# A graph layer's edge table: edges sorted by node within each partition, and column slices of at most 160 tiles

### What does this kernel compute?

```python
h   = relu(layernorm(x))                       # x: (50000, 128)
agg = segment_sum(edge_attr, src, 50000)       # edge_attr: (25000, 128)
z   = concat([h, agg], -1)                     # (50000, 256)
z   = silu(z @ W1 + b1)                        # W1: (256, 256)
z   = z @ W2 + b2                              # W2: (256, 128)
z   = layernorm(z) * gamma + beta
out = x + (z + h)
```

### What was edited?

Each partition now holds 200 whole edges (125 partitions of 200; the other three hold a node number outside the graph). VectorE makes a key of node and column for each edge and sorts the 200 keys of its partition in falling order, eight at a time: a maximum instruction writes the eight largest, and a replacement strikes them out. The sorting of the next 16 columns is spread between the steps of the present ones. Node and column are unpacked from the sorted keys. In sorted order column n of all partitions holds nodes from a narrow range, so each column works on a slice of the tiles (`WINDOWS[n]`, at most 160 of 392): tile one-hot, three matmuls and ranking are that wide. Ranks are all read by ScalarE. The slot one-hots are made one column at a time, each by two instructions that compare and multiply. The two words of the table hold the edge and node in other fields. An edge outside its slice would be missing from the table; the total of the table's excess then sends the kernel on its spill path.

```diff
-BATCH = 7
-SLOT_COLUMNS = 12
-UNROLL = 4 * BATCH
-LAG_TABLE = 2 * BATCH
-DVE_RANKS = (2, 9, 16)
+SORTED = 8
+UNROLL = 40
+LAG_SLOT = 8
+LAG_TABLE = 10
+WINDOW_SPREAD = 4.0
+WINDOW_MARGIN = 10.0
...
-    EC = -(-edges // P)
+    EC = next(n for n in range(-(-edges // P), edges + 1) if edges % n == 0 and n % SORTED == 0)
...
+    def window(n):
+
+        middle = (n + 0.5) / EC
+        reach = WINDOW_SPREAD * math.sqrt(middle * (1.0 - middle) / EC) + WINDOW_MARGIN / EC
+        first = max(0.0, 1.0 - middle - reach) * nodes
+        final = min(1.0, 1.0 - middle + reach) * (nodes - 1)
+        return slice(int(first) // BLOCK * TILES, (int(final) // BLOCK + 1) * TILES)
+
+    WINDOWS = [window(n) for n in range(EC)]
+    WIDEST = max(w.stop - w.start for w in WINDOWS)
+    SORTS = [slice(0, SORTED)] + [slice(n, n + 2 * SORTED) for n in range(SORTED, EC, 2 * SORTED)]
...
             def rank_of(column):
 
-                if column.number() in DVE_COLUMNS:
-                    return
                 s = column.ring(STREAMS)
                 act.wait_ge(counted, column.number(1, 1))
-                nc.scalar.activation(junk_rank[:, s, :], counts[s][:, 0:NT], ACT.Relu, bias=neg_big[:],
+                nc.scalar.activation(junk_rank[:, s, width(column)], counts[s][:, WINDOWS[column.number()]], ACT.Relu,
+                                     bias=neg_big[:],
                                      accum_out=rank[:, bass.ds(column.number(), 1)]).then_inc(ranked, 1)
...
-                    pe.wait_ge(slot_hot, batch_number(late.number()) + 1)
-                    nc.tensor.matmul(table[late.ring(PAIRS)][:, 0:NT],
+                    pe.wait_ge(slot_hot, late.number(1, 1))
+                    nc.tensor.matmul(table[late.ring(PAIRS)][:, WINDOWS[late.number()]],
                                      hot_slot[:, late.ring(UNROLL)].rearrange("p w r -> p (w r)"),
-                                     hot_tile[:, late.ring(UNROLL), :], **add).then_inc(slot_free, 1)
+                                     hot_tile[:, late.ring(UNROLL), width(late)], **add).then_inc(slot_free, 1)
...
+            nc.vector.scalar_tensor_tensor(out=keys[:], in0=srci[:], scalar=float(1 << COLUMN_BITS), in1=column_no[:],
+                                           op0=ALU.mult, op1=ALU.add).then_inc(sort_step, 1)
+
+            def largest(n):
+
+                dve.wait_ge(sort_step, 2 * n + 1)
+                nc.vector.max(out=top[:, n * SORTED:(n + 1) * SORTED], in_=keys[:]).then_inc(sort_step, 1)
+
+            def strike(n):
+
+                dve.wait_ge(sort_step, 2 * n + 2)
+                nc.vector.match_replace(out=keys[:], in_to_replace=top[:, n * SORTED:(n + 1) * SORTED],
+                                        in_values=keys[:], imm_value=-1.0).then_inc(sort_step, 1)
+
+            def field(dst, at, s1, o1, s2, o2):
+
+                return nc.vector.tensor_scalar(out=dst[:, at], in0=top_i[:, at], scalar1=s1, scalar2=s2, op0=o1, op1=o2)
+
+            def as_integers(at, number):
+
+                dve.wait_ge(sort_step, 2 * (at.stop // SORTED))
+                nc.vector.tensor_copy(top_i[:, at], top[:, at]).then_inc(unpacked, 1)
...
+            def word_fields(at, number):
+
+                field(column_of, at, (1 << COLUMN_BITS) - 1, band, None, ALU.bypass)
+                field(node_low, at, 3 + COLUMN_BITS, shr, 7, band)
+                field(node_high, at, 6 + COLUMN_BITS, shr, 15, band).then_inc(fields_made, 1)
...
+            def sort_ahead(column):
+
+                here = sort_group(column)
+                place = column.number() - SORTS[here].start
+                if here + 1 < len(SORTS):
+                    if place == 0:
+                        largest(2 * here + 1)
+                    elif place == 1:
+                        strike(2 * here + 1)
+                    elif place == 2:
+                        largest(2 * here + 2)
+                    elif place == 3:
+                        as_integers(SORTS[here + 1], here + 1)
+                    elif place == 4:
+                        tile_fields(SORTS[here + 1], here + 1)
+                    elif place == 5:
+                        tiles(SORTS[here + 1], here + 1)
+                    elif place == 6 and here + 2 < len(SORTS):
+                        strike(2 * here + 2)
+                if place == 6:
+                    word_fields(SORTS[here], here)
+                elif place == 7:
+                    words_of(SORTS[here], here)
...
-                nc.vector.tensor_tensor(
-                    out=is_slot[:, 0:many], in0=iota_slot[:, place % STREAMS:place % STREAMS + many],
-                    in1=rank[:, columns].unsqueeze(2).to_broadcast([P, many, CAP]),
-                    op=ALU.is_equal).then_inc(slot_step, 1)
-                if ranking is not None:
-                    rank_of(ranking)
-                dve.wait_ge(slot_step, number + 1)
-                nc.vector.tensor_tensor(
-                    out=hot_slot[:, place:place + many],
-                    in0=is_slot[:, 0:many].unsqueeze(2).to_broadcast([P, many, 2, CAP]),
-                    in1=word[:, columns, :].unsqueeze(3).to_broadcast([P, many, 2, CAP]),
-                    op=ALU.mult).then_inc(slot_hot, 1)
+                dve.wait_ge(words_ready, sort_group(column) + 1)
+                dve.wait_ge(ranked, column.number(1, 1))
+                n = column.number()
+                for w in range(2):
+                    done = nc.vector.tensor_scalar(out=hot_slot[:, column.ring(UNROLL), w],
+                                                   in0=iota_slot[:, column.ring(STREAMS) // PAIRS],
+                                                   scalar1=rank[:, n:n + 1], scalar2=word[w][:, n:n + 1],
+                                                   op0=ALU.is_equal, op1=ALU.mult)
+                done.then_inc(slot_hot, 1)
 
             def column_step(column):
                 if column.exists(EC):
+                    sort_ahead(column)
+                    if column.number() == SORTS[sort_group(column)].start:
+                        dve.wait_ge(unpacked, 3 * sort_group(column) + 3)
 
                     dve.wait_ge(slot_free, column.number(1, 1))
-                    nc.vector.tensor_scalar(out=hot_tile[:, column.ring(UNROLL), :], in0=iota_tile[:],
+                    nc.vector.tensor_scalar(out=hot_tile[:, column.ring(UNROLL), width(column)],
+                                            in0=iota_tile[:, WINDOWS[column.number()]],
                                             scalar1=tile_of[:, bass.ds(column.number(), 1)], scalar2=None,
                                             op0=ALU.is_equal).then_inc(tile_hot, 1)
...
+                late = column.plus(-LAG_SLOT)
+                if late.exists(EC):
+                    one_hot_slots(late)
```

More of the change, by code:

```diff
@@ L1 @@
+import math
 from contextlib import ExitStack
@@ L27 @@
 BIG = 128.0
-BATCH = 7
-SLOT_COLUMNS = 12
-UNROLL = 4 * BATCH
-LAG_TABLE = 2 * BATCH
-DVE_RANKS = (2, 9, 16)
-LAG_DVE_RANK = 4
-DVE_RANKS_FRONT = (2, 5, 8, 11)
-DVE_RANK_END = 193
+SORTED = 8
[4 more added lines that the diff above has]
+WINDOW_MARGIN = 10.0
 RAMP = 3
-BATCH_END = 4
 RSQRT_SEED = 0x5F3759DF
 CUBIC = 0.375 ** 0.5
-OUTSIDE = 1 << 20
+OUTSIDE = (1 << 16) - 1
+COLUMN_BITS = 8
 class Item:
@@ L117, in gnn_layer @@
     LAST_SMALLS = 9
-    assert all((place + LAG_DVE_RANK) % BATCH == BATCH - 1 for place in DVE_RANKS)
-    assert EC - BATCH + BATCH_END == DVE_RANK_END and NT % (BATCH * TILES) == 0
-    assert FULL % 16 and FULL > 16 and REST
+    assert FULL % 16 and 16 < FULL < P and EC < 1 << COLUMN_BITS and nodes <= OUTSIDE < 1 << 16
     assert EC % UNROLL == 0 and UNROLL % STREAMS == 0 and NT <= 512
+    def window(n):
[7 more added lines that the diff above has]
+    SORTS = [slice(0, SORTED)] + [slice(n, n + 2 * SORTED) for n in range(SORTED, EC, 2 * SORTED)]
+    assert SORTS[-1].stop == EC
     GROUP = max(n for n in range(1, 129) if edges % n == 0)
@@ L145, in gnn_layer @@
         iota_tile = sb("iota_tile", [P, NT], F16)
-        iota_slot = sb("iota_slot", [P, SLOT_COLUMNS, CAP], F16)
+        iota_slot = sb("iota_slot", [P, STREAMS // PAIRS, CAP], F16)
+        own_row = sb("own_row", [P, 1], F32)
         iota_node = sb("iota_node", [P, P], F32)
@@ L150, in gnn_layer @@
         neg_big = sb("neg_big", [P, 1], F32)
-        neg_cap = sb("neg_cap", [P, 1], F32)
+        cap = sb("cap", [P, 1], F32)
         warm = sb("warm", [P, 1], F32)
-        zeros_rank = sb("zeros_rank", [P, NT], BF16)
         srci = sb("srci", [P, EC], I32)
[L156 to L160, removed]
+        column_no = sb("column_no", [P, EC], I32)
+        keys = sb("keys", [P, EC], F32)
+        top = sb("top", [P, EC], F32)
+        top_i = sb("top_i", [P, EC], I32)
+        tile_high = sb("tile_high", [P, EC], I32)
+        tile_low = sb("tile_low", [P, EC], I32)
         tile_of = sb("tile_of", [P, EC], F32)
-        word = sb("word", [P, EC, 2], F16)
```

(164 more changed lines are left out.)

14 lines of the change are left out of this document (3 added, 11 removed).

### Where does the old version spend its time?

How to read it: one execution, slowest core, us unless ns; L and a number is a source line. 1 busy time by engine, 2 the same in 40 slices (tenths; PEclk the granted TensorE clock), 3 DMA queues, 4 the chain that set the end, 5 groups by cost and what they waited for, 6 DMA issues and landing times.

```text
span 762.0 us, 15386 instructions
## 1 busy us (share of the span) xinstructions
PE 714.5 (94%) x4554; PEld 590.7 (78%) x4554; DVE 713.9 (94%) x2275; ACT 630.0 (83%) x2034; POOL 503.0 (66%) x414
## 2 busy tenths in 40 slices
PE   7999998699999999999999999999989999999994
PEld 3555546588888888888888888788878888888893
DVE  8999998999999999999999999999989999999998
ACT  7999985588878787878788888878878887888893
POOL 3000007778887888888778787777777777878860
PEclk9999999999999999999999999999999999999998
DMA  5000000233232323242323232323223232322112
GB/s 205 1 2 1 2 1 23 52 104 114 97 121 89 127 84 133 81 132 77 133 76 130 81 126 82 118 91 127 80 75 132 76 130 80 132 71 77 50 68 79
DMA packets 28265, 65.89 MB, mean 86 GB/s; under 512 B 8473, under 2 KB 10028, under 8 KB 28180
## 3 DMA queue, kind: packets, MB, share of 16 engines
q1 hardware_dynamic: 15604, 51.90, 18.6%
q0 software_dynamic: 12576, 12.99, 6.4%
HBM read 52.05 MB, written 25.60 MB: 102 GB/s over the span
## 4 chain that ended last, share of the span: by engine, by line
PE 63%; ACT 13%; DVE 8%; issue 7%; another core or an unknown queue 5%; POOL 1%; DMA 0%; POOLq 0%; DVEq 0%
PE y L741 14%; PE pre L716 8%; PE pre L717 7%; PE pre L721 7%; PE za L702 7%; PE za L687 6%; PE y L658 4%; ACT H L539 4%; ACT junk_sq L586 3%; ACT S L556 2%; PE za L653 2%; PE pre L653 2%; PE za L646 2%; PE pre L646 2%
## 5 line engine op out<-in xcount | busy, mean ns | idle before, releaser
L436 POOL DMA_INDIRECT G<-in_edge_attr_dram,slot_edge x388 | 492.7, 1270 | 127.7 <-issue 112.6
L741 PEld LDWEIGHTS y<-w2c,S 128*128 128x128 f32 (+1 forms) x1556 | 188.3, 191 | 8.0
L741 PE MATMUL y<-w2c,S 128*128 128x128 f32 (+1 forms) x1556 | 189.2, 275 | 0.0
L716 PE MATMUL pre<-hi,w1h 128*128 128x512 f32 (+1 forms) x392 | 163.1, 416 | 6.4 <-issue 1.5
L539 ACT ACTIVATE H<-X,shift,rstd 128x128 f32<-128x128 f32 x392 | 162.7, 500 | 2.9 <-DVE shift L882 2.4
L717 PE MATMUL pre<-hi,w1l 128*128 128x512 f32 (+1 forms) x392 | 154.6, 394 | 1.6 <-issue 1.4
L1022 DVE TENSOR_TENSOR lo<-za,hi 128x1024 fp32r<-128x1024 f32 (+1 forms) x98 | 119.3, 1217 | 33.3 <-ACT hi L549 24.8
L556 ACT ACTIVATE S<-pre,b1c 128x512 f32<-128x512 f32 (+1 forms) x196 | 128.0, 715 | 15.3 <-remote 10.9
L721 PE MATMUL pre<-lo,w1h 128*128 128x512 f32 (+1 forms) x392 | 123.9, 395 | 4.8 <-issue 4.7
L702 PE MATMUL za<-HOT,G 128*128 128x128 f32 (+1 forms) x784 | 105.6, 277 | 1.7 <-issue 0.9
L824 DVE BATCH_NORM_STATS2 stat<-X 128x6 f32<-128x128 f32 x392 | 106.9, 282 | 0.1
(11 more groups left out here) (154 smaller groups left out, 1044.6 us busy)
## 6 DMA issues: line engine op xcount, KB each, us to landing
X<-in_x_dram SPq DMA_DIRECT2D x48, 512.0 KB
out_dram<-R SPq DMA_DIRECT2D x48, 512.0 KB
G<-in_edge_attr_dram,slot_edge POOLq DMA_INDIRECT x388
X<-in_x_dram SPq DMA_DIRECT2D x1, 424.0 KB
out_dram<-R SPq DMA_DIRECT2D x2, 192.0 KB
w1f<-in_L_gnn_W_dram SPq DMA_DIRECT2D x1, 256.0 KB
w2f<-in_L_gnn_W_dram SPq DMA_DIRECT2D x1, 128.0 KB
srci<-in_src_dram SPq DMA_DIRECT2D x1, 85.8 KB
```

The source lines that it names most:

```text
L436: nc.gpsimd.indirect_dma_start(G[b.j][:, t, :], None, source, bass.IndirectOffsetOnAxis(ap=slot_edge[:, bass.ds(b.number(TILES, t), 1)], a ...
L716: nc.tensor.matmul(pre[m][:, w], w1h[:, k, cols], hi[c][:, k, w], start=(k == 0), stop=False)
L741: done = nc.tensor.matmul(places[t][0:r], S[c][:, m, t * r:(t + 1) * r], w2c[:, m, :], start=False, stop=True, skip_group_check=True)
```

### How fast was the old version?

| | |
|---|---|
| median of 3 runs | 757.94 us (754.4 to 758.24) |
| the profiled execution's own time | 763.57 us |
| its span | 762.0 us |
| TensorE busy | 714.5 us (94%) |
| VectorE busy | 713.9 us (94%) |
| ScalarE busy | 630.0 us (83%) |
| GpSimd busy | 503.0 us (66%) |
| DMA traffic | 65.89 MB |
| mean granted TensorE clock | 0.994 |

### What was expected?

VectorE was taken to bound the table stage: slot one-hots 0.42, tile one-hot 0.17, maximum and replacement 0.07, fields 0.05, sum 0.71 us a column. That makes 142 us for 200 columns, 40 us more: 796 us, 774 to 815.

### Faster or slower?

The kernel now needs 5.1% more time.

The changed kernel takes 795.0 us (median of 10 runs, 793.19 to 806.85), where the kernel before, run beside it, took 761.3 us (10 runs) after the 757.94 us of its first three. The ratio is 1.0507, with a 95% interval of 1.0449 to 1.0564: 5.1% slower. It is taken from the fast executions of each kernel alone, without those that lie over 1.5% above its fastest, and so is larger than the ratio of the two medians. The predicted 796 us is met within 1 us.

The account below looks back on a forecast made before the run.

Parts of the forecast that it names:

- the stage: Table stage, about 6 to 109 us: grows from 102 us to 142 us for 200 columns, 40 us more.
- the slot one-hots: VectorE, table stage: two instructions a column, about 0.21 us each, 0.42 us together, in place of batches at 0.22 us.
- VectorE decides: Table stage: TensorE and ScalarE get shorter instructions, VectorE gets more work and sets the time, 0.71 us a column.
- the tile one-hot: VectorE, table stage: shorter, with one scalar, taken as 0.17 us a column.
- maximum and replacement: VectorE sorting: each scans 200 keys in some 0.28 us for eight columns, 0.07 us a column.
- the fields: VectorE, table stage: nine small field instructions for sixteen columns add 0.05 us a column.
- the forecast's floor of 0.15 us for a tile one-hot: VectorE, table stage: the shorter tile one-hot, with one scalar, can't fall below 0.15 us.
- an overlap of 0.08 us: VectorE queue: back to back, an instruction begins about 0.08 us before the last one's end.
- The way to a faster kernel that the forecast named: VectorE, table stage: scalar fetches hide, a column costs about 0.4 us, stage 80 us, time near 737 us; faster 0.09.

### Why was the prediction right?

The forecast was that VectorE, full already, gets more work per column, and that the stage grows by its sum. The main cause of the slower time is the new form of the slot one-hots: two instructions a column that read two per-partition scalars each (operands with one value for each partition) take 0.41 us of VectorE, where the batches for seven columns took 0.22 us a column. Put alone into the kernel before, this form gave 797.7 us against 759.3 beside it; taken out of the changed kernel, 768.8 us in place of 795.0.

**What sets the pace.** It was forecast that VectorE decides, since TensorE and ScalarE get shorter instructions. Between 57 and 85 us VectorE is now busy for 28.00 of 28 us, TensorE for 22.59 and ScalarE for 18.88, and TensorE waits for the tile one-hots. Two of three full engines were relieved and the third got more to do; here the third alone sets the time of the stage.

**The sum of a column.** Forecast, then measured from start to start: the slot one-hots 0.42 and 0.41 us; the tile one-hot 0.17 and 0.17 at 160 tiles; maximum and replacement 0.07 and 0.08 (0.28 + 0.34 us for eight columns); the fields 0.05 and 0.05; in all 0.71 us by either, and 0.70 us as the mean of the 200 columns. The mean is lower because the slices narrow at both ends of the order; the forecast's floor of 0.15 us for a tile one-hot was too high, since at 32 and 72 tiles it takes 0.12 and 0.14 us. The replacement came out a little dearer than forecast, since a separate loading of the eight values, 0.08 us, goes ahead of it. The stage was forecast to grow by 40 us, from 102 to 142; from the first tile one-hot to the end of the last slot one-hot it took 103.2 us before and takes 139.4 now, the first gather indices come 36.7 us later, and the median rose from 757.9 us (761.3 in all ten runs) to 795.0 us. That the 796 us were met within 1 us is therefore partly luck: the stage grew by 3 us less than forecast, and single executions of the changed kernel range from 793.1 to 806.9 us.

**What a per-partition scalar costs.** The size of the slot one-hots was derived from the lengths of three 24-element instructions with none, one and two such scalars (0.18, 0.23 and 0.29 us), less an overlap of 0.08 us. The difference came out right, 0.205 us, but both of its parts came out larger: in the changed kernel's profile a slot one-hot is 0.31 us long (311 ns in this row, the mean of 400) and the next instruction begins 0.10 us before its end. That the two slips cancel is luck.

```profile
L949 DVE TENSOR_SCALAR hot_slot<-iota_slot,rank,word 128x64 f16<-128x64 f16 x400 | 102.5, 311 | 0.0
```

A second scalar added to the tile one-hots moved the end of the stage by 11.9 us over 200 instructions, 0.06 us each (814.8 us in all), and the same multiplication with a constant did not move it (797.4 us). So the read of the second scalar is what costs, not the arithmetic and not the mere presence of an instruction. The way to a faster kernel that the forecast named, in which these reads hide behind the preceding instruction, does not happen: a slot one-hot holds the queue for 0.205 us from its start to the next start, although plain field instructions on 16 elements follow each other every 0.08 us. One that reads a single scalar (`own_row`) takes 0.14 us (82.38 to 82.52), so the first scalar seems to cost about 0.06 us as well; this was read from the trace and not tried alone.

```profile
81.48 0.18 DVE L814 TENSOR_SCALAR column_of<-top_i 128x16 int32<-128x16 int32 x1
81.56 0.18 DVE L814 TENSOR_SCALAR node_low<-top_i 128x16 int32<-128x16 int32 x1
81.64 0.18 DVE L814 TENSOR_SCALAR node_high<-top_i 128x16 int32<-128x16 int32 x1
...
82.30 0.18 DVE L842 SCALAR_TENSOR_TENSOR word<-node_low,column_of 128x16 f32<-128x16 int32 x1
82.38 0.24 DVE L844 TENSOR_SCALAR word<-node_high,own_row 128x16 f32<-128x16 int32 x1
82.52 0.27 DVE L962 TENSOR_SCALAR hot_tile<-iota_tile,tile_of 128x152 f16<-128x152 f16 x1
```

The Trainium skill, Vector Engine (DVE) Microarchitecture Reference, section 5.2 (Measured stream behaviour on trn2), gives one-source and two-source instructions about 75 ns each after queue overlap, plus 1.04 ns per column. By these figures, as estimates, an instruction on 16 elements would take 0.09 us, the maximum over 200 keys 0.28 us, and a slot one-hot on 64 elements at most 0.14 us. The rows agree for the plain field instructions (0.08 us) and for the maximum (0.28 us); they do not agree for the slot one-hot with its two scalars (0.205 us), which that section doesn't tell apart, and the measurement decides.

**Why sorting and slices brought nothing back.** The tile one-hot shrank from 392 tiles to 160 at most, but only from 0.23 to 0.17 us: 0.06 us for 232 elements, or 0.26 ns an element, so most of it does not depend on the width. The Trainium skill, VectorE: DVE Perf Modes, sections "Specifications" and "The perf-mode tier table", gives VectorE a clock of 0.96 GHz and `tensor_scalar` on bf16 data in SBUF a 4× mode; four elements a cycle would be 0.26 ns an element, an estimate. The 0.26 ns of these rows, whose data are 16-bit floats, agree with it. Moving all ranks to ScalarE saves another 0.06 us a column on VectorE (24 ranks of 0.49 us from start to start, over 196 columns). Sorting and its fields cost 0.13 us. The three nearly cancel: with the slot one-hots made in batches again (768.8 us) the sorted kernel finished its table 4.4 us later than the kernel before, of which four more columns alone are 2 us. That kernel still took about 10 us more than the 759.3 us beside it (ratio 1.003 to 1.0232), and why the rest of it was lost stays open.

### What carries over to other kernels?

Where several engines are full in a stage, the engine that ends up with the most work decides what a change is worth, as VectorE did here, so add up that engine's instructions from start to start and leave the relief of the others out. Count small VectorE instructions by their operands before their elements: here a plain one on 16 elements cost 0.08 us of queue and each per-partition scalar about 0.06 us more, so two batched instructions over broadcast operands, at 1.87 us for eight columns, beat sixteen 64-element ones at 3.3 us. Narrowing an operand is worth only its share that grows with the width, 0.06 of 0.23 us for the tile one-hots cut from 392 to 160 tiles.

### What did the runs show of the hardware that was not expected?

TensorE's granted clock differed between executions of the table stage without setting its pace. In the changed kernel's profile it was 1.00 (the 2.4 GHz level) from 57 to 85 us, with TensorE busy for 22.59 of 28 us. In the kernel with the second scalar read it was 0.50 (the 1.2 GHz level) from 40 to 160 us, with TensorE busy for 85 of 120 us:

```profile
40.00:160.50 120.50, 84.77 (x480) 39.02 (x480) 119.17 (x609) 75.25 (x321) 0.00 (x0) 0.50 0.00 1
160.50:190.50 30.00, 27.62 (x162) 20.18 (x160) 26.45 (x109) 18.54 (x41) 22.99 (x20) 0.98 0.15 39
```

VectorE stayed full at either level, and the stage of that kernel was longer by the 11.9 us that its scalar reads account for. Executions of the changed kernel itself point the same way: at a mean clock of 0.90 four took 793.1 to 795.0 us and one 806.9, at 0.99 four took 793.2 to 795.0 and three 797.9 to 806.6.
